# A graph attention layer with a feed-forward layer: GpSimd takes each pair of weight chunks ahead of the V split of the same round, and ScalarE takes one chunk behind the exponentials

## The chip, the cores and the metric

The kernel runs on one core of one Trainium2 chip. The metric is the time of the whole kernel on the device in microseconds (us). The engines are TensorE (PE in the profile; PEld are its weight loads), VectorE (DVE), ScalarE (ACT), GpSimd (POOL) and the queue that issues transfers (SP). Each runs its own list of instructions strictly in order and meets the others only through semaphores.

## The reference, cut to what matters

The graph has 384 nodes of 1024 features, and attention has 16 heads of width 64. Everything is float32.

```python
q = x @ wq.T + bq;  k = x @ wk.T + bk;  v = x @ wv.T + bv
q2 = (q @ wiq.T + biq).reshape(N, H, D).transpose(1, 0, 2)
k2 = (k @ wik.T + bik).reshape(N, H, D).transpose(1, 0, 2)
v2 = (v @ wiv.T + biv).reshape(N, H, D).transpose(1, 0, 2)
scores = jnp.einsum('hnd,hmd->hnm', q2, k2) * scale + mask[None]
attn = jax.nn.softmax(scores, axis=-1)
out = jnp.einsum('hnm,hmd->hnd', attn, v2)
out = out.transpose(1, 0, 2).reshape(N, OUT_F)
x = x + out @ wo.T + bo          # x was normalised ahead of the layer
x = x + ffn(layernorm(x))        # quantised gate, up and down projections
```

The change touches the stage that computes `q2`, `k2`, the scores, the softmax and `out`, pair of heads by pair of heads, and the start of `out @ wo.T`.

## The kernel before

**Weights.** Each float32 operand is split into a high and a low part, and each product is three matmuls (`passes`, L619): high by high, high by low, low by high. The weights come as 56 chunks of 128 x 1024. A chunk is loaded by SP into one of two places of `stage` (chunk number modulo 2). ScalarE copies its high part into `ring[0]` (`high`, L441) and raises `w_high`; GpSimd subtracts that from the staged chunk and writes the low part into `ring[1]` (`low`, L361), in four instructions of 128 x 256, and raises `w_low`. The ring has four places. TensorE waits for `w_low` of a chunk in `begin`, and raises `w_used` behind it. SP loads chunk c as soon as the low part of chunk c-2 is done, since that frees its place in `stage`.

Chunks 32 to 47 are the inner projections of q and k, one chunk for each and for each of eight pairs of heads (the text calls a pair a unit, u = 0 to 7). Chunks 48 to 55 are `wo`. Chunks 52 to 55 don't go into the ring but into areas that have come free: `spare_high` (L447) and `spare_low` (L384) make their parts, the low one in one instruction.

**A unit.** TensorE makes the scores (`score`, L722), VectorE scales them, adds the mask and takes each row's extreme (`masked`, L1109), which raises `greatest_in`; ScalarE takes the exponential (`exps`, L515); VectorE divides (`normalise`, L1122); TensorE turns the probabilities (`turn_probs`, L734); ScalarE and VectorE take their high and low parts out of PSUM (`probs_high`, L451, and `probs_low`, L941); and TensorE multiplies them by V (`weigh`, L619 with the tiles PT and VZ), once for each of the two heads h of the unit.

**The V split.** `weigh(u, h)` needs the high and low part of V for this head, in `VZ[h]`. There is one such buffer for each h. GpSimd writes it in `pair_v(u)`: for each h a cast (L393) and a subtraction (L396), 128 x 192 elements each. Ahead of the cast it waits for `o_full`, which tells that the head h of the unit before has been weighed. Behind the subtraction it raises `vp_low`, and `weigh(u, h)` waits until that counts 2u + h + 1.

**The round.** TensorE's list for u = 0 to 4 is: `score(u + 1)`; the projection with chunk 37 + 2u; `weigh(u, 1)`; `turn_probs(u + 1)` for both heads; the projection with chunk 38 + 2u; `weigh(u + 1, 0)`. ScalarE's is: `exps(u + 1)`, `k_high`, `o_take`, `probs_high(u + 1)`, then the high parts of chunks 39 + 2u and 40 + 2u, then `q_high`. Behind these rounds follow units 6 and 7, in which `output` (the product with `wo`) fills the places of the projections: `turn_probs(6)`, `output` with chunks 48 and 49, `weigh(6, 0)`, `score(7)` around `output` with chunk 50, `weigh(6, 1)`, `output` with chunks 52 and 53, `turn_probs(7)`, and so on. This part is called the tail below.

Of the kernel before, what the change touches and what calls it, by code (L numbers as in the profile page):

```python
# [39 lines left out]
RING = 4  # L40
STAGE = 2
PIECES = [slice(q * C // 4, (q + 1) * C // 4) for q in range(4)]
CV, CIV, CQ, CK, CPAIR, CO = 0, 8, 16, 24, 32, 48
# [13 lines left out]
def gnn_ffn(nc, x, weights, biases, bias_o, edge_cols, edge_rows, edge_w, clips,  # L57
            w_gate_up, w_down, key_rows, down_scale_row, out):
    with ExitStack() as ctx:
# [97 lines left out]
        def wo_chunk(c):  # L157

            if c < RING:
                return [ring[i][:, c, :] for i in range(2)]  # L160
            area, at_c = (QT, (c - RING) * C) if c < 7 else (AT, 0)
            return [area[i][:, :, :].rearrange("p k n -> p (k n)")[:, at_c:at_c + C] for i in range(2)]
# [173 lines left out]
        @block.gpsimd  # L336
        def _(pool):
            pool.memset(ident[:, :], 0.0).then_inc(consts, 1)
            pool.memset(wide[:, :], 0.0).then_inc(consts, 1)
            pool.memset(tri[:, :], 1.0).then_inc(consts, 1)  # L340
            pool.memset(ones[:, :], 1.0).then_inc(consts, 1)
            for w in range(4):
                ins = pool.memset(kinds[:, w:w + 1], float(w))
            ins.then_inc(consts, 1)
            pool.wait_ge(consts, 5)
            pool.affine_select(out=ident[:, :], in_=ident[:, :], compare_op=ALU.not_equal, fill=1.0,
                               base=0, pattern=[[-1, P]], channel_multiplier=1).then_inc(consts, 1)
            pool.affine_select(out=wide[:, 2 * P:3 * P], in_=wide[:, 2 * P:3 * P], compare_op=ALU.not_equal,
                               fill=1.0, base=0, pattern=[[-1, P]], channel_multiplier=1).then_inc(consts, 1)

            pool.affine_select(out=tri[:, :], in_=tri[:, :], compare_op=ALU.is_ge,
                               fill=0.0, base=-1, pattern=[[1, P]], channel_multiplier=-1).then_inc(consts, 1)
            pool.iota(iota_i, pattern=[[1, N]], base=0, channel_multiplier=0).then_inc(consts, 1)

            pool.iota(code_e[:, :], pattern=[[4, EC]], base=CODE_LOW + 127,
                      channel_multiplier=0).then_inc(consts, 1)

            def low(c, slot):
                pool.wait_ge(w_high, c + 1)
                for piece in PIECES:  # L360
                    ins = pool.tensor_tensor(ring[1][:, slot, piece], stage[:, slot % STAGE, piece],  # L361
                                             ring[0][:, slot, piece].bitcast(F32), ALU.subtract)
                ins.then_inc(w_low, 1)

            for c in range(CIV):
                low(c, c % RING)

                if c == 2:
                    pool.wait_ge(bc_in, 16)
                    pool.wait_ge(y_ready, NT)  # L370
                if c >= 2:
                    m, hf = (c - 2) // 2, c % 2
                    cs = slice(hf * HC, (hf + 1) * HC)
                    pool.tensor_tensor(X[:, m, cs], X[:, m, cs], bo_bc[:, cs], ALU.add).then_inc(bo_added, 1)  # L374
            with pool.Fori(0, 6) as i:
                for j in range(4):
                    low(4 * i + (CIV + j), j)
            for c in range(CPAIR, CPAIR + 4):
                low(c, c % RING)

            def spare_low(c):
                pool.wait_ge(w_high, c + 1)
                high, low_part = wo_chunk(c - CO)
                pool.tensor_tensor(low_part, stage[:, c % STAGE, :], high.bitcast(F32), ALU.subtract).then_inc(w_low, 1)  # L384

            pool.wait_ge(vz_clear, 1)

            def pair_v(u):

                for h, r in enumerate(ROWS):  # L390
                    if u:
                        pool.wait_ge(o_full, 2 * u + h - 1)
                    pool.tensor_copy(VZ[h][0][:, :, r], V2[:, :, u * P + h * D:u * P + h * D + D]).then_inc(vp_high, 1)  # L393
                    pool.wait_ge(vp_high, 2 * u + h + 1)
                    pool.sem_inc(vp_seen, 1)
                    pool.tensor_tensor(VZ[h][1][:, :, r], V2[:, :, u * P + h * D:u * P + h * D + D],  # L396
                                       VZ[h][0][:, :, r].bitcast(F32), ALU.subtract).then_inc(vp_low, 1)

            pair_v(0)
            for c in range(CPAIR + 4, 39):  # L400
                low(c, c % RING)
            for u in range(5):
                pair_v(u + 1)
                for c in (39 + 2 * u, 40 + 2 * u):
                    low(c, c % RING)
            low(49, 1)
            pair_v(6)
            low(50, 2)
            low(51, 3)
            spare_low(52)  # L410
            pair_v(7)
            for c in range(53, CHUNKS):
                spare_low(c)

            for t in range(0, 2 * NT, 2):
                pool.wait_ge(d_scaled, t + 1)
                pool.tensor_tensor(X[:, t // 2, 0:HC], X[:, t // 2, 0:HC], V2[:, t // 2, 0:HC], ALU.add  # L417
                                   ).then_inc(y_out[0], 1)
# [3 lines left out]
        def _(act):  # L422
# [20 lines left out]
            def spare_high(c):  # L443

                act.wait_ge(stage_in[c % STAGE], 16 * (c // 2 + 1))
                act.wait_ge(w_used, RING + (CO if c == CHUNKS - 1 else CO - 1))
                act.activation(wo_chunk(c - CO)[0], stage[:, c % STAGE, :], ACT.Copy).then_inc(w_high, 1)  # L447
# [28 lines left out]
            with act.Fori(0, 2) as i:  # L476
                for j in range(4):
                    high(2 * i + ((CIV + AHEAD + j) // 2), 4 * i + (CIV + AHEAD + j), (j + AHEAD) % RING)
                    if j == 3:
                        act.wait_ge(w_used, 4 * i + (RING + CIV + 4))  # L480
                        act.wait_ge(ffn_q, 4 * i + (4 + 2))
                        for m in range(NT):
                            act.activation(V2[:, m, bass.ds(i * HC, HC)], PS[:, INNER_V[m], :], ACT.Copy  # L483
                                           ).then_inc(acc_free, 1)
                    act.wait_ge(ffn_full, 4 * i + (j + 1))
                    if j < IT:
                        i0, iw = I_TILES[j]
                        act.activation(guT[:, :, bass.ds(I_F * i + i0, iw)], gu_ps[:, :, 0:iw], ACT.Copy)
                    for t, (_, iw) in enumerate(I_TILES):
                        ins = act.activation(wdT[0:iw, t, bass.ds(4 * P * i + j * P, P)], dn_ps[0:iw, t, :], ACT.Copy)  # L490
                    ins.then_inc(ffn_evac, 1)
# [20 lines left out]
            def exps(p, h):  # L512
                act.wait_ge(greatest_in, 2 * p + h + 1)
                for m in range(NT):
                    ins = act.activation(SM[h][:, m, :], SM[h][:, m, :], ACT.Exp, scale=-1.0,  # L515
                                         bias=smx[:, 0, h * NT + m:h * NT + m + 1],
                                         accum_out=smx[:, 2, h * NT + m:h * NT + m + 1])
                ins.then_inc(exp_done, 1)

            def o_take(u):  # L520
                act.wait_ge(o_full, 2 * u + 2)
                act.activation(XT[0][:, u, :], PS[:, OUT, 0:N], ACT.Identity,
                               bias=bias[:, BIAS_IV + u:BIAS_IV + u + 1]).then_inc(o_high, 1)
# [5 lines left out]
            def pair_high(c):  # L529
                high(c // 2, c, c % RING)  # L530
# [26 lines left out]
            probs_high(6, 1)  # L557
            pair_high(50)
            pair_high(51)
            spare_high(52)  # L560
            exps(7, 0)
            exps(7, 1)
            o_take(6)
            spare_high(53)
            probs_high(7, 0)
# [22 lines left out]
            for i, (_, iw) in enumerate(I_TILES):  # L588
                act.wait_ge(gu_full, i + 1)
                act.activation(sig[0:iw, i, :], PS[0:iw, GATE[i], 0:N], ACT.Sigmoid,  # L590
                               scale=wsc[0:iw, 2, i:i + 1]).then_inc(sig_ready, 1)

            act.wait_ge(h_scale, 1)
            for i, (_, iw) in enumerate(I_TILES):
                act.activation(hid[0:iw, i, :], hid[0:iw, i, :], ACT.Copy,
                               scale=gmx[0:iw, 12:13]).then_inc(ht_ready, 1)
# [707 lines left out]
```

## Time and profile before

| | us |
|---|---|
| median of three runs | 413.4 |
| lowest and highest | 410.36 and 414.94 |
| the profiled execution, on the device | 410.36 |
| its span, first to last instruction | 408.4 |
| TensorE busy | 361.4 (88%) |
| VectorE busy | 267.3 (65%) |
| GpSimd busy | 201.8 (49%) |
| ScalarE busy | 170.3 (42%) |
| mean granted TensorE clock | 0.961 |

The profiled execution is the fastest of the three. Its span is 2.0 us shorter than its time. A granted clock of 1.00 is TensorE's 2.4 GHz and 0.50 is 1.2 GHz.

### The profile page before, as it was taken

What the parts mean: (1) busy time and instruction counts of PE and PEld (TensorE: products, weight loads), DVE (VectorE), ACT (ScalarE), POOL (GpSimd) and SP (SyncE); (2) the same over time, 40 slices, a digit from 0 to 9 for tenths busy, and PEclk for the clock granted to TensorE, in tenths of its full rate; (3) what the DMA queues carried; (4) which work ended last, traced back from release to release, by engine and by line L of the source; (5) the groups of instructions that cost most, each with busy time, mean ns of one, the idle gap of its engine ahead of it and who ended that gap; (6) DMA issues with size and microseconds to landing.
All of it is one profiled execution on the core that took longest, in us unless ns stands there. A gap on an engine that the chain in (4) does not pass through costs nothing.

```text
span 408.4 us, 6439 instructions
## 1 busy us (share of the span) xinstructions
PE 361.4 (88%) x2064; PEld 311.8 (76%) x2065; DVE 267.3 (65%) x622; ACT 170.3 (42%) x331; POOL 201.8 (49%) x270
## 2 busy tenths in 40 slices
PE   0869989697899999999997999999999949995973
PEld 0769977575677777999997999999999738883531
DVE  4998699977677865543417466676576653396377
ACT  2521335253722122324336485585585454224530
POOL 2695997446253424387880624625628663100003
PEclk9987999899999999999999999999999998997887
DMA  8354675553331121233431203113113230100004
GB/s 296 135 193 143 233 258 204 193 180 133 100 102 53 53 101 51 79 115 116 150 110 52 93 11 104 55 51 103 54 52 110 97 120 39 49 2 0 2 0 154
DMA packets 14212, 42.32 MB, mean 104 GB/s; under 512 B 1908, under 2 KB 3180, under 8 KB 14188
## 3 DMA queue, kind: packets, MB, share of 16 engines
q1 hardware_dynamic: 13254, 40.80, 29.5%
q10 hardware_dynamic: 934, 1.22, 0.8%
q8 instruction: 13, 0.21, 0.2%
q14 instruction: 11, 0.09, 0.1%
HBM read 40.41 MB, written 1.61 MB: 103 GB/s over the span
## 4 chain that ended last, share of the span: by engine, by line
PE 64%; POOL 14%; issue 7%; DVE 6%; DMA 4%; ACT 3%; SPq 0%; ACTq 0%; POOLq 0%; DVEq 0%
PE PS L619 47%; POOL ring L361 12%; PE PS L694 6%; PE PS L734 4%; PE PS L722 3%; DMA stage<-in_weights 3%; PE PS L882 2%; POOL QT L384 1%; DMA V<-in_w_down 1%; PE PS L842 1%; POOL X L374 1%; DVE X L1245 1%; DVE V L1242 1%; ACT scratch L515 1%; ACT ring L441 1%
## 5 line engine op out<-in xcount | busy, mean ns | idle before, releaser
L361 POOL TENSOR_TENSOR ring<-stage,ring 128x256 fp32r<-128x256 f32 x208 | 162.6, 813 | 110.8 <-ACT ring L441 110.8
L619 PE MATMUL PS<-XT,ring 128*128 128x384 f32 x576 | 119.3, 353 | 5.3 <-issue 5.1
L619 PEld LDWEIGHTS PS<-XT,ring 128*128 128x128 f32 x576 | 102.7, 193 | 9.8 <-issue 6.3
L441 ACT ACTIVATE ring<-stage 128x1024 fp32r<-128x1024 f32 x52 | 54.6, 1070 | 11.7 <-DMA stage<-in_weights 11.6
L515 ACT ACTIVATE scratch<-scratch,smx 128x384 f32<-128x384 f32 x48 | 28.9, 603 | 19.6 <-DVE smx L1109 19.6
L619 PE MATMUL PS<-ring,AT 128*128 128x512 f32 x144 | 35.8, 403 | 0.7 <-ACT V L483 0.7
L619 PE MATMUL PS<-QT,ring 128*128 128x384 f32 x192 | 36.3, 344 | 0.0
L619 PE MATMUL PS<-AT,ring 128*128 128x384 f32 x192 | 35.2, 338 | 0.0
L694 PE MATMUL PS<-scratch 128*128 128x384 bf16 x156 | 34.4, 330 | 0.0
L619 PEld LDWEIGHTS PS<-AT,ring 128*128 128x128 f32 x192 | 33.1, 188 | 1.5 <-issue 1.5
L619 PEld LDWEIGHTS PS<-QT,ring 128*128 128x128 f32 x192 | 33.9, 192 | 0.3 <-issue 0.2
L619 PEld LDWEIGHTS PS<-ring,AT 128*128 128x128 f32 x144 | 27.3, 194 | 6.3 <-ACT V L483 0.8
L1109 DVE CUSTOM_DVE_ANT_0 scratch<-PS,scratch 128x384 f32<-128x384 f32 x48 | 24.2, 555 | 11.1 <-PE PS L722 11.1
L417 POOL TENSOR_TENSOR X<-X,V 128x512 f32<-128x512 f32 x3 | 3.8, 1263 | 53.3 <-DVE V L1242 53.3
L467 ACT ACTIVATE AT<-PS,bias 128x384 f32 x16 | 9.3, 582 | 45.4 <-PE PS L619 45.4
L619 PE MATMUL PS<-PT,VZ 128*128 128x384 f32 x144 | 27.8, 336 | 0.0
L1048 DVE TENSOR_SCALAR scratch<-iota,ecol 128x384 bf16<-128x384 f16 x52 | 24.3, 468 | 5.1 <-PE PS L661 2.5
L941 DVE TENSOR_TENSOR PT<-PS,PT 128x384 fp32r<-128x384 f32 x48 | 23.2, 547 | 6.7 <-ACT PT L451 6.6
L619 PEld LDWEIGHTS PS<-PT,VZ 128*128 128x128 f32 x144 | 25.2, 188 | 0.5 <-issue 0.2
L451 ACT ACTIVATE PT<-PS 128x384 fp32r<-128x384 f32 x48 | 19.8, 503 | 8.2 <-PE PS L734 7.7
L1050 DVE TENSOR_SCALAR scratch<-iota,ecol 128x384 bf16<-128x384 f16 x52 | 22.8, 438 | 0.0
L467 ACT ACTIVATE QT<-PS,bias 128x384 f32 x8 | 4.7, 581 | 43.4 <-PE PS L619 43.4
(176 smaller groups left out, 502.0 us busy)
## 6 DMA issues: line engine op xcount, KB each, us to landing
stage<-in_weights SPq DMA_DIRECT2D x56, 512.0 KB, 3.3
scratch<-key_rows SPq DMA_DIRECT2D x8, 448.0 KB, 4.2
V<-in_w_gate_up SPq DMA_DIRECT2D x5, 512.0 KB, 4.5
out<-X SPq DMA_DIRECT2D x6, 256.0 KB, 2.1
V<-in_w_down SPq DMA_DIRECT2D x6, 176.0 KB, 4.8
X<-in_x SPq DMA_DIRECT2D x2, 512.0 KB, 5.5
X<-in_x ACTq DMA_DIRECT2D x1, 512.0 KB, 5.1
guT<-in_bias_o ACTq DMA_DIRECT2D x1, 512.0 KB, 7.5
```

Of the source, the lines that this page charges most:

```text
L361: ins = pool.tensor_tensor(ring[1][:, slot, piece], stage[:, slot % STAGE, piece], ring[0][:, slot, piece].bitcast(F32), ALU.subtract)
L441: act.activation(ring[0][:, slot, :], stage[:, slot % STAGE, :], ACT.Copy).then_inc(w_high, 1)
L451: act.activation(dst, PS[:, bank, 0:N], ACT.Copy).then_inc(t_high, 1)
L467: act.activation(dst[0][:, bass.ds(4 * i + j, 1), :].rearrange("p k n -> p (k n)"), PS[:, PROJ + j % 2, 0:N], ACT.Identity, bias=bias[:, b ...
L515: ins = act.activation(SM[h][:, m, :], SM[h][:, m, :], ACT.Exp, scale=-1.0, bias=smx[:, 0, h * NT + m:h * NT + m + 1], accum_out=smx[:, 2, ...
L619: ins = pe.matmul(outs, lhs[a], rhs[b], start=start and n == 0, stop=stop and n == 2, skip_group_check=True)
L694: ins = pe.matmul(PS[:, ACC + s, 0:N], onehot[:, slot, 0, s * P:(s + 1) * P], onehot[:, slot, 1, :], start=False, stop=False, skip_group_c ...
L734: ins = pe.transpose(PS[:, turn_bank(u, h, m), n * P:(n + 1) * P], SM[h][:, n, m * P:(m + 1) * P], ident[:, :])
L941: dve.tensor_tensor(low, PS[:, bank, 0:N], high.bitcast(F32), ALU.subtract).then_inc(t_low, 1)
L1048: dve.tensor_scalar(onehot[:, s, 0, :], iota[:, :], ecol[:, SRC, bass.ds(e, 1)], ecol[:, VAL, bass.ds(e, 1)], ALU.is_equal, ALU.mult)
L1050: dve.tensor_scalar(onehot[:, s, 1, :], iota[:, :], ecol[:, DST, bass.ds(e, 1)], None, ALU.is_equal).then_inc(oh_ready, 1)
L1109: ins = dve.tensor_tensor_reduce(SM[h][:, m, :], PS[:, score_bank(p, h, m), 0:N], mask[:, m, :], -SCALE, 3e38, ALU.add, ALU.min, smx[:, 0, ...
```

## The change

Two lists are written in another order; no instruction is added or taken away, and the wait values stay as they were.

On GpSimd, `pair_v(u + 1)` for u = 0 to 4 stood ahead of the low parts of chunks 39 + 2u and 40 + 2u, and now stands behind them. `pair_v(6)` stood behind chunk 49, and now stands behind chunk 50. `pair_v(7)` stays behind chunk 52. On ScalarE, the high part of chunk 52 stood ahead of both `exps` of unit 7, and now stands behind them.

```diff
             pair_v(0)
-            for c in range(CPAIR + 4, 39):
+            for c in range(CPAIR + 4, 48):
                 low(c, c % RING)
-            for u in range(5):
-                pair_v(u + 1)
-                for c in (39 + 2 * u, 40 + 2 * u):
-                    low(c, c % RING)
+                if c % 2 == 0 and c >= 40:
+                    pair_v((c - 38) // 2)
+            low(48, 0)
+            pair_v(5)
             low(49, 1)
+            low(50, 2)
             pair_v(6)
-            low(50, 2)
             low(51, 3)
             spare_low(52)
             pair_v(7)
...
             pair_high(50)
             pair_high(51)
-            spare_high(52)
             exps(7, 0)
             exps(7, 1)
+            spare_high(52)
             o_take(6)
```

GpSimd at the first round. L361 are low parts (four instructions to a chunk), L393 and L396 the two steps of the V split for one head. The rows at the top are the end of `pair_v(0)`, those at the bottom the start of `pair_v(1)`.

```order
 L393 CAST VZ<-V 128x3x64
 L396 TENSOR_TENSOR VZ<-V,VZ 128x3x64
-L361 TENSOR_TENSOR ring<-stage,ring 128x256 x12
+L361 TENSOR_TENSOR ring<-stage,ring 128x256 x20
 L393 CAST VZ<-V 128x3x64
 L396 TENSOR_TENSOR VZ<-V,VZ 128x3x64
```

The three chunks 36 to 38 between the two units have become five, 36 to 40. From there on every `pair_v` stands two chunks later than it did, up to `pair_v(5)`.

GpSimd at the start of the tail, from the end of `pair_v(5)` to the start of `pair_v(7)`. L384 is the low part of chunk 52.

```order
 L393 CAST VZ<-V 128x3x64
 L396 TENSOR_TENSOR VZ<-V,VZ 128x3x64
-L361 TENSOR_TENSOR ring<-stage,ring 128x256 x12
+L361 TENSOR_TENSOR ring<-stage,ring 128x256 x8
 L393 CAST VZ<-V 128x3x64
 L396 TENSOR_TENSOR VZ<-V,VZ 128x3x64
 L393 CAST VZ<-V 128x3x64
 L396 TENSOR_TENSOR VZ<-V,VZ 128x3x64
-L361 TENSOR_TENSOR ring<-stage,ring 128x256 x8
+L361 TENSOR_TENSOR ring<-stage,ring 128x256 x4
 L384 TENSOR_TENSOR QT<-stage,QT 128x1024
```

Between units 5 and 6 stood chunks 47, 48 and 49; now there are 49 and 50. Between units 6 and 7 stood 50, 51 and 52; now there are 51 and 52.

ScalarE in the tail. L441 are the high parts of chunks 50 and 51, L447 those of chunks 52 and 53, L515 the exponentials of unit 7, L522 is `o_take(6)`.

```order
 L451 ACTIVATE PT<-PS 128x384 x6
 L441 ACTIVATE ring<-stage 128x1024 x2
+L515 ACTIVATE scratch,smx<-scratch,smx 128x384 x6
 L447 ACTIVATE QT<-stage 128x1024
-L515 ACTIVATE scratch,smx<-scratch,smx 128x384 x6
 L522 ACTIVATE XT<-PS,bias 128x384
 L447 ACTIVATE QT<-stage 128x1024
```

The high part of chunk 52 now stands behind six exponentials. TensorE's, VectorE's and SP's lists are the same as before.

## Rows read from the trace of the kernel before

**Rows 1.** TensorE's waits, 232 to 345 us: total us, times, longest.

```profile
PE PS L619 <- POOL QT L384: 5.3, 2, 3.5
```

**Rows 2.** TensorE in time, one round: start, us, line, tiles, count [idle before].

```profile
237.51 1.73 PE L619 MATMUL PS<-PT,VZ 128*128 128x384 f32 x9
239.08 2.13 PE L734 MATMUL PS<-ident,scratch 128*128 128x128 f32 x18
240.96 4.43 PE L619 MATMUL PS<-QT,ring 128*128 128x384 f32 x24
245.23 1.72 PE L619 MATMUL PS<-PT,VZ 128*128 128x384 f32 x9
```

**Rows 3.** GpSimd in time, the same round.

```profile
239.31 0.34 POOL L393 CAST VZ<-V 128x192 fp32r<-128x192 f32 x1 [5.92 <-PE PS L619]
...
243.17 5.60 POOL L361 TENSOR_TENSOR ring<-stage,ring 128x256 fp32r<-128x256 f32 x8 [2.74 <-ACT ring L441]
248.71 0.34 POOL L393 CAST VZ<-V 128x192 fp32r<-128x192 f32 x1
249.23 0.59 POOL L396 TENSOR_TENSOR VZ<-V,VZ 128x192 fp32r<-128x192 f32 x1 [0.18 <-POOL VZ L393]
```

**Rows 4.** ScalarE in time, the same round.

```profile
239.76 2.39 ACT L451 ACTIVATE PT<-PS 128x384 fp32r<-128x384 f32 x6
241.98 2.06 ACT L441 ACTIVATE ring<-stage 128x1024 fp32r<-128x1024 f32 x2
```

**Rows 5.** GpSimd's waits, 232 to 345 us.

```profile
POOL VZ L393 <- PE PS L619: 25.5, 5, 5.9
```

**Rows 6.** TensorE in time, the tail.

```profile
318.33 3.00 PE L619 MATMUL PS<-ring,XT 128*128 128x512 f32 x12
321.16 1.75 PE L619 MATMUL PS<-PT,VZ 128*128 128x384 f32 x9
...
330.02 1.63 PE L619 MATMUL PS<-QT,XT 128*128 128x512 f32 x6 [1.78 <-POOL QT L384]
335.13 2.50 PE L619 MATMUL PS<-QT,XT 128*128 128x512 f32 x6 [3.48 <-POOL QT L384]
```

**Rows 7.** GpSimd in time, the tail.

```profile
315.09 0.48 POOL L393 CAST VZ<-V 128x192 fp32r<-128x192 f32 x1
315.75 0.60 POOL L396 TENSOR_TENSOR VZ<-V,VZ 128x192 fp32r<-128x192 f32 x1 [0.18 <-POOL VZ L393]
...
327.61 2.36 POOL L384 TENSOR_TENSOR QT<-stage,QT 128x1024 fp32r<-128x1024 f32 x1 [1.79 <-ACT QT L447]
```

**Rows 8.** ScalarE in time, the tail.

```profile
326.47 1.06 ACT L447 ACTIVATE QT<-stage 128x1024 fp32r<-128x1024 f32 x1 [5.37 <-DMA stage<-in_weights]
327.44 0.60 ACT L515 ACTIVATE scratch<-scratch,smx 128x384 f32<-128x384 f32 x1
...
331.02 0.56 ACT L522 ACTIVATE XT<-PS,bias 128x384 fp32r<-128x384 f32 x1
```

**Rows 9.** VectorE in time, the last score tile of head 0, unit 7.

```profile
327.14 0.08 DVE L1109 DVE_READ_ACCUMULATOR2_ANT smx<- 128x1 f32 x1
```

**Rows 10.** Busy time by stretch: its length, PE busy (count), ..., granted clock, DMA share, GB/s.

```profile
28.50:32.00 3.50, 1.95 (x6) 1.98 (x7) 3.46 (x8) 0.00 (x0) 3.50 (x5) 0.50 0.42 145
32.00:35.80 3.80, 3.80 (x14) 3.80 (x14) 3.48 (x6) 0.00 (x0) 1.84 (x2) 0.57 0.36 82
...
73.00:76.40 3.40, 0.30 (x2) 0.00 (x0) 3.26 (x11) 0.00 (x0) 1.57 (x3) 0.98 0.71 230
76.40:79.70 3.30, 3.18 (x17) 2.71 (x18) 3.16 (x6) 1.91 (x5) 0.00 (x0) 0.51 0.75 262
...
98.50:100.30 1.80, 0.01 (x1) 0.01 (x1) 1.80 (x3) 0.00 (x0) 1.80 (x3) 1.00 0.00 0
100.30:103.00 2.70, 2.70 (x21) 2.32 (x22) 1.43 (x5) 1.89 (x5) 0.52 (x1) 1.00 0.37 108
...
335.80:339.00 3.20, 3.20 (x13) 2.71 (x12) 0.17 (x1) 0.54 (x2) 0.00 (x0) 0.50 0.51 164
```

## The prediction, made before the changed kernel ran

> **What bounds the kernel now.** I first asked the view of waits who makes TensorE wait in the stage that the change touches, from 232 us to 345 us. It shows two waits of 5.3 us in all, both for the low part of a `wo` chunk in the tail [rows 1]. In the rounds TensorE waits for nobody. So time is gained there only if TensorE gets less work, which this change doesn't do, and everything that arrives late for TensorE lengthens the kernel. TensorE's row in time gives the steady round [rows 2]: `turn_probs` begins at 239.08 us and ends at 240.96, the projection with the even chunk takes 4.27 us, and `weigh(u + 1, 0)` begins at 245.23. Call the end of `turn_probs` T; this `weigh` starts at T + 4.27.
>
> Then I read GpSimd and ScalarE in the same round. ScalarE takes the turned probabilities out (six copies from 239.76), and only then copies the high parts of the next two chunks, from 241.98 [rows 4]. GpSimd makes their low parts from 243.17, which is T + 2.21, and is through with them at 248.71, 5.54 us later, where it casts V [rows 3]. The tempting row is GpSimd's largest wait: 25.5 us in five casts of V that wait for TensorE to have weighed the unit before [rows 5]. Behind the last cast shown there (239.31 plus some 1 us) GpSimd was idle again for 2.74 us, and what ended that was ScalarE's high part [rows 3]. So the five long waits held back no low part. They were spent before the next chunk could have been touched.
>
> **The rounds.** Before, `pair_v(u + 1)` for head 0 stood ahead of these two chunks, and was long done; even its head 1 was cast at 239.31, T - 1.65 [rows 3]. Now it stands behind them. ScalarE's list in the rounds is unchanged, so the low parts still begin at T + 2.21: moving them ahead of the V split gains them nothing. They end at 248.71, T + 7.75. The cast and the subtraction end at 249.23 + 0.59 = 249.82, T + 8.86 [rows 3]. `weigh(u + 1, 0)` must wait for that, where before it began at T + 4.27: a wait of 8.86 - 4.27 = 4.59 us, and I take 4.6 with the semaphore. Nothing covers it, since TensorE's list has `score(u + 2)` behind this `weigh`, and it can't go past. The split of head 1 follows within 1.1 us and is needed 8 us later. That the work behind is late shifts the next T by as much, and the next low parts with it, because ScalarE's copies hang on T. So it does not average out but comes in each round: five times, u = 0 to 4, for units 1 to 5, which is 5 x 4.6 = 23.0 us.
>
> A second term is TensorE's clock, which the stretches by busy time show [rows 10]. From 73.00 to 76.40 TensorE did 0.30 us of work, and from 76.40 to 79.70 it was granted 0.51, the level of 1.2 GHz. Around 28.5 us the work came back at 0.50 (1.95 us of it, then 3.80 at 0.57). In the tail an idle stretch of 3.48 us [rows 6] is followed by 3.20 us at 0.50. A single idle stretch of 1.8 us, 98.50 to 100.30, left the clock at 1.00. The new waits of 4.6 us are longer than each stretch that was followed by the low level, so I expect it in every round. A low stretch of 3.20 us with TensorE busy throughout does 1.6 us of full-speed work and so costs 1.6 us. The nearest row on the other side is the start of the kernel, with 5.75 us of work at the low level, which costs about half of it, 2.9 us. Below, the cost can be 0 if the clock holds. I take 1.6, since two of the three places had that length: 5 x 1.6 = 8.0 us.
>
> On the clock the Trainium skill ("TensorE: Matmul & The Clock Gate", "HAM oscillation — how this bites in real kernels") describes exactly such a loop, in which a wait ahead of every tile makes every tile start at the low clock again. By that the sum keeps the term of 8.0 us; no round of the kernel before has such a wait, so no row confirms the repetition.
>
> **The tail.** Let T now be the end of `turn_probs(6)`, 318.33 us before. Chunk 50 behaves as a chunk of the rounds: its low part begins at T + 2.2 and takes 2.8 (half of the pair's 5.54 to 5.60 [rows 3]), to T + 5.0. `pair_v(6)`, which was done before, now follows it: head 0 took from 315.09 to 315.75 + 0.60, 1.26 us [rows 7], so it is there at T + 6.3. TensorE has `output` with chunks 48 and 49 as cover, to T + 2.83 (321.16) [rows 6]. The wait is 3.4 us, as long as those after which the clock fell, so 3.4 + 1.6 = 5.0 us.
>
> From `weigh(6, 0)` (W, 321.16 before) I follow chunk 52. Before, its high part ran on ScalarE at 326.47, ahead of the exponentials, and its low part from 327.61 to 329.97 let TensorE go on at 330.02, W + 8.86 [rows 6 to 8]. Now the six exponentials come first. They need the extremes of head 0, there at 327.22, W + 6.06 [rows 9], and take 3.58 us (327.44 to 331.02 [rows 8]). The high part then takes W + 9.7 to W + 10.75, and the low part (0.1 us later, 2.36 us [rows 7]) ends at W + 13.2. That is 4.4 us later than W + 8.86. `pair_v(7)` and the low part of chunk 53 follow on GpSimd as before, and TensorE's second wait, for chunk 53 at 335.13, moves by the same 4.4 us. The exponentials gain 1 us by the swap, but `turn_probs(7)` stands behind `output` with chunk 53 in TensorE's list, so nobody uses it. The transfers of chunks 52 and 53 start when the low parts of 50 and 51 are done, and are not last here: that of chunk 52 starts at T + 5.0, 1.3 us ahead of `weigh(6, 0)`, and has until W + 9.7. The stalls around chunks 52 and 53 were long enough before to bring the low clock, so no clock term is added: 4.4 us.
>
> **The sum.** 23.0 + 8.0 + 5.0 + 4.4 = 40.4 us. One small thing goes off: before, ScalarE waited for chunk 49 with `exps(6)` behind it, and that chunk lands early enough now; I give it 0.3 us. So 40.1 us, and against the profiled execution's 410.36 us (span 408.4) that is 450.5 us. That execution is the lowest of three, whose median is 413.4; I round up to 451 and leave the rest of this difference to the upper end. From no change a measurement of this kernel can tell about 1%.
>
> **The rivals.**
>
> *The clock holds.* If the short loops of waits cost no clock, five rounds cost 23.0, the tail 3.4 + 4.4, less 0.3: 30.5 us, or 441 us. Against it speaks that every idle stretch of 3.2 us or more above was followed by the low level. Chance 0.08. The Trainium skill ("TensorE: Matmul & The Clock Gate", "What's actually happening") says that the ramp penalty is under 1% of a typical kernel's span, which would be this rival or at most 4 us above it. The trace before already has a mean clock of 0.961 without such a loop, so I keep the rows' price.
>
> *The clock stays low for longer after each wait.* With 2.9 us instead of 1.6 at six places: 30.5 + 17.4 = 47.9 us, or 458 us. For it speaks the start of the kernel, where the low level lasted through 7 us [rows 10]; against it that there work was slow in coming back, while here it runs densely. Chance 0.08.
>
> *Not slower: the low parts come early and the V split is covered.* If the V splits' waits on TensorE (25.5 us [rows 5]) were what held the low parts back, removing them would let the low parts start before T. The point from which it decides: the split of head 0 must end by 245.23, so with 1.11 us for it and 5.54 for the two chunks the low parts must start by 238.6, 4.6 us earlier than 243.17. Then the rounds cost nothing, the tail can at best lose its two waits, and the time is 405 to 411 us. Against it: the high parts they subtract run at 241.98, behind copies that need `turn_probs` [rows 4], and their place in ScalarE's list isn't moved. Chance 0.02. The order shown with the change rules out that the change doesn't do what it says.
>
> *Only the rounds stall.* If chunk 52 in the tail is not last, because what TensorE loses ahead of it has already covered the exponentials, the 4.4 us vanish: 446 us. The arithmetic above counts from `weigh(6, 0)`, which shifts both, so I don't believe it; chance 0.05, within the range.
>
> **How the numbers follow.** The forecast has 0.75, the clock holding 0.08, the longer low level 0.08, rounds alone 0.05, not slower 0.02, something unseen 0.02. The forecast's own range is 446 to 456, from one or two rounds with 0 or 2.9 us of clock cost and from the 4.5 us between the runs before. The range that reaches to both clock rivals is 440 to 460. Slower by over 1% holds every case but the last two and half of the unseen: 0.97. Within 1% has 0.015, faster 0.015.
>
> **What would show it.** In the profile of the changed kernel GpSimd's wait for TensorE ahead of the V casts (25.5 us in five) should be gone, and GpSimd should still wait for ScalarE's high part ahead of each pair of low parts. TensorE should have a new group of waits, L619 on VZ of L396, six of them, five of 4.6 us and one of 3.4. Each round should be 4.6 + 1.6 = 6.2 us longer. The granted clock should be at 0.5 for about 3 us in each round, where it was 1.00. In the tail the low part of chunk 52 should end 13.2 us behind the start of `weigh(6, 0)`. I am wrong if these waits are shorter than 4 us, which would mean that the low parts start earlier than T + 2.2 or run faster, or if the clock behaves otherwise.

## The result, and the profile after

The changed kernel takes 454.4 us in the median of four runs (453.5 to 455.4); the kernel before takes 414.1 us (410.4 to 414.9). The ratio is 1.099, with a 95% interval of 1.092 to 1.107: slower, by some 40 us. The profiled execution took 452.42 us with a span of 450.4 us, against 410.36 and 408.4 before. That is 42.1 us more on a forecast of 40.1.

First the view of TensorE's waits from 232 us to the end of the tail, which answers [rows 1]:

```profile
PE PS L619 <- POOL VZ L396: 25.2, 6, 4.4
PE PS L619 <- POOL QT L384: 7.8, 2, 6.3
```

The first row is new. Six times TensorE waits for the second step of the V split. The second row has grown from 5.3 us. GpSimd's view of waits over the same stretch has lost the row of [rows 5], the 25.5 us of V casts that wait for TensorE, and this one is left at its top:

```profile
POOL ring L361 <- ACT ring L441: 79.6, 6, 15.0
```

GpSimd waits before each pair of chunks, and for nothing but ScalarE. Read alone, the lost row of 25.5 us would look like a success.

One round in time, on TensorE (answers to [rows 2]; the columns are start, length, line, tiles, count, and the idle time before with what ended it):

```profile
240.25 2.13 PE L734 MATMUL PS<-ident,scratch 128*128 128x128 f32 x18
242.13 4.44 PE L619 MATMUL PS<-QT,ring 128*128 128x384 f32 x24
250.99 3.25 PE L619 MATMUL PS<-PT,VZ 128*128 128x384 f32 x9 [4.42 <-POOL VZ L396]
254.17 1.97 PE L722 MATMUL PS<-K,Q 64*128 64x384 f32 x18
...
263.79 4.43 PE L619 MATMUL PS<-QT,ring 128*128 128x384 f32 x24
272.64 3.25 PE L619 MATMUL PS<-PT,VZ 128*128 128x384 f32 x9 [4.42 <-POOL VZ L396]
275.81 2.96 PE L722 MATMUL PS<-K,Q 64*128 64x384 f32 x18
```

on GpSimd (answers to [rows 3]):

```profile
244.35 5.54 POOL L361 TENSOR_TENSOR ring<-stage,ring 128x256 fp32r<-128x256 f32 x8 [10.39 <-ACT ring L441]
249.84 0.34 POOL L393 CAST VZ<-V 128x192 fp32r<-128x192 f32 x1
250.35 0.59 POOL L396 TENSOR_TENSOR VZ<-V,VZ 128x192 fp32r<-128x192 f32 x1 [0.18 <-POOL VZ L393]
```

and on ScalarE (answers to [rows 4]):

```profile
240.93 2.39 ACT L451 ACTIVATE PT<-PS 128x384 fp32r<-128x384 f32 x6
243.16 2.06 ACT L441 ACTIVATE ring<-stage 128x1024 fp32r<-128x1024 f32 x2
```

With T = 242.13, the low parts begin at T + 2.22 (before: T + 2.21), the V split of head 0 is done at 250.35 + 0.59 = 250.94, T + 8.81, and `weigh` begins at 250.99, T + 8.86. In all five rounds this last distance is 8.85 or 8.86 us, where it was 4.27. The wait shown, 4.42, is less than the 4.59 by which `weigh` is late, because the profile shows the last matmul of a group to a modelled end (the group of 24 is shown as 4.43 us long, but without a wait the next one starts 4.27 us behind it). The `weigh` itself, nine matmuls, lasts 3.25 us instead of 1.72, and in the second round shown the scores are slow as well (2.96 us, against 1.97 in the first and 1.84 in the kernel before).

What makes them slow is in the view of stretches (length, TensorE's busy time and count, the other engines, then granted clock, share of DMA and GB/s; answers to [rows 10]):

```profile
246.60:251.00 4.40, 0.01 (x1) 0.01 (x1) 0.62 (x1) 0.58 (x1) 4.22 (x8) 1.00 0.33 119
251.00:254.70 3.70, 3.70 (x13) 3.26 (x15) 0.00 (x0) 0.00 (x0) 0.82 (x2) 0.54 0.39 142
...
268.20:272.60 4.40, 0.02 (x1) 0.00 (x0) 0.62 (x1) 0.58 (x1) 4.22 (x8) 0.87 0.36 119
272.60:278.60 6.00, 5.96 (x27) 5.38 (x27) 0.88 (x3) 0.00 (x0) 0.87 (x2) 0.52 0.26 87
...
355.40:358.50 3.10, 0.02 (x2) 0.01 (x1) 0.00 (x0) 0.07 (x1) 2.92 (x6) 1.00 0.00 0
358.50:362.00 3.50, 3.50 (x23) 2.96 (x24) 0.76 (x3) 0.00 (x0) 3.32 (x6) 1.00 0.42 150
```

After each of the five waits the clock is at the low level: for 3.3 to 3.7 us of work in the first, third and fifth round, for 6.0 us in the second and fourth (the first two are shown). After the wait of 3.1 us ahead of `weigh(6, 0)` it isn't.

The tail on TensorE (answers to [rows 6]):

```profile
352.39 3.02 PE L619 MATMUL PS<-ring,XT 128*128 128x512 f32 x12
358.49 1.84 PE L619 MATMUL PS<-PT,VZ 128*128 128x384 f32 x9 [3.08 <-POOL VZ L396]
...
371.96 2.93 PE L619 MATMUL PS<-QT,XT 128*128 128x512 f32 x6 [6.30 <-POOL QT L384]
376.38 2.93 PE L619 MATMUL PS<-QT,XT 128*128 128x512 f32 x6 [1.50 <-POOL QT L384]
```

and on ScalarE and GpSimd (answers to [rows 7, 8]):

```profile
364.68 0.62 ACT L515 ACTIVATE scratch<-scratch,smx 128x384 f32<-128x384 f32 x1 [9.20 <-DVE smx L1109]
...
368.29 1.04 ACT L447 ACTIVATE QT<-stage 128x1024 fp32r<-128x1024 f32 x1
...
369.40 2.50 POOL L384 TENSOR_TENSOR QT<-stage,QT 128x1024 fp32r<-128x1024 f32 x1 [7.14 <-ACT QT L447]
```

The exponentials now stand in front, and wait 9.20 us for the scores of unit 7. These come as far behind `weigh(6, 0)` as before: the exponentials start 6.19 us behind it, and the extremes they need were there after 6.06 us. The high part of chunk 52 begins when the last of them ends, and its low part is done at 369.40 + 2.50 = 371.90, 13.4 us behind the start of `weigh(6, 0)`.

### The profile page after: what moved, and what is told of

It is laid out like the page before. It is cut to its first block, busy times and chain, and to the rows that moved or that the text cites. A ratio compares the mean times of both kernels' runs of the same rounds, so it can differ in the third digit from the quotient of the medians.

```text
span 450.4 us, 6440 instructions
## 1 busy us (share of the span) xinstructions
PE 374.3 (83%) x2065; PEld 320.1 (71%) x2065; DVE 268.6 (60%) x622; ACT 170.4 (38%) x331; POOL 200.8 (45%) x270
## 4 chain that ended last, share of the span: by engine, by line
PE 56%; POOL 21%; ACT 8%; issue 7%; DVE 5%; DMA 3%; SPq 0%; ACTq 0%; POOLq 0%; DVEq 0%
PE PS L619 41%; POOL ring L361 17%; PE PS L694 6%; PE PS L722 4%; ACT PT L451 3%; ACT ring L441 2%; DMA stage<-in_weights 2%; ACT scratch L515 2%; PE PS L842 2%; PE PS L882 2%; DMA V<-in_w_down 1%; PE PS L734 1%; POOL QT L384 1%; POOL VZ L396 1%; POOL X L374 1%
## 5 line engine op out<-in xcount | busy, mean ns | idle before, releaser
L361 POOL TENSOR_TENSOR ring<-stage,ring 128x256 fp32r<-128x256 f32 x208 | 163.4, 818 | 173.2 <-ACT ring L441 173.1
L441 ACT ACTIVATE ring<-stage 128x1024 fp32r<-128x1024 f32 x52 | 54.6, 1070 | 11.8 <-DMA stage<-in_weights 11.7
L619 PE MATMUL PS<-PT,VZ 128*128 128x384 f32 x144 | 35.3, 400 | 25.2 <-POOL VZ L396 25.2
L515 ACT ACTIVATE scratch<-scratch,smx 128x384 f32<-128x384 f32 x48 | 28.9, 604 | 61.2 <-DVE smx L1109 61.2
L619 PEld LDWEIGHTS PS<-PT,VZ 128*128 128x128 f32 x144 | 30.8, 229 | 27.6 <-POOL VZ L396 27.2
L619 PE MATMUL PS<-ring,AT 128*128 128x512 f32 x144 | 34.8, 395 | 0.4 <-ACT V L483 0.4
L1050 DVE TENSOR_SCALAR scratch<-iota,ecol 128x384 bf16<-128x384 f16 x52 | 22.8, 438 | 0.0
L619 PE MATMUL PS<-QT,XT 128*128 128x512 f32 x54 | 16.0, 450 | 7.8 <-POOL QT L384 7.8
```

The lines of the kernel that those rows point to most:

```text
L441: act.activation(ring[0][:, slot, :], stage[:, slot % STAGE, :], ACT.Copy).then_inc(w_high, 1)
L619: ins = pe.matmul(outs, lhs[a], rhs[b], start=start and n == 0, stop=stop and n == 2, skip_group_check=True)
L1050: dve.tensor_scalar(onehot[:, s, 1, :], iota[:, :], ecol[:, DST, bass.ds(e, 1)], None, ALU.is_equal).then_inc(oh_ready, 1)
```

## The experiments

Executions of one kernel differ by some 5 us (before: 409 to 415 us), and in the ten traces the stage in question begins anywhere between 214.0 and 219.5 us, though the lists ahead of it are the same. So beside the times I give the length of the stage in each profiled execution. It runs from the start of the projection with chunk 35, which stands ahead of `turn_probs(0)`, to the start of the group of 18 matmuls of `output` behind `weigh(7, 1)`. In the kernel before that is 215.02 to 348.94, 133.9 us; in the changed one 216.64 to 390.62, 174.0 us, 40.1 us more.

| kernel | median, us | ratio to before (95%) | stage, us |
|---|---|---|---|
| changed | 454.4 | 1.099 (1.092 to 1.107) | 174.0 |
| 1: ScalarE's part alone | 416.5 | 1.014 (1.009 to 1.018) | 137.6 |
| 2: GpSimd's part alone | 450.1 | 1.094 (1.089 to 1.098) | 170.8 |
| 3: changed, waits filled with matmuls | 442.6 | 1.075 (1.070 to 1.080) | 164.1 |
| 4: V split between the two chunks | 421.0 | 1.025 (1.017 to 1.033) | 143.4 |
| 5: head 1's split alone behind them | 414.1 | 1.002 (0.998 to 1.007) | 133.2 |
| 6: changed, high parts early | 421.9 | 1.021 (1.015 to 1.027) | 141.8 |
| 7: high parts early, tail in a new order | 405.7 | 0.982 (0.978 to 0.987) | 128.2 |
| 8: as 7, the first two as before | 405.8 | 0.986 (0.979 to 0.992) | 128.5 |

Each ratio is against executions of the kernel before that ran alongside, whose median lay between 411.9 and 414.2 us. A median of one row and one of another can be compared to some 2 us only; the stages compare more closely.

**1. ScalarE's part alone.**

```diff
-            spare_high(52)
             exps(7, 0)
             exps(7, 1)
+            spare_high(52)
```

> Only ScalarE's part of the change: the high part of chunk 52 behind both exponentials of unit 7; GpSimd's list as in the kernel before. Theory (the high part is late by the exponentials): the low part of chunk 52 ends 13.2 us behind the start of weigh(6, 0) instead of 8.9, that of chunk 53 some 4 us later than before, so 4 to 4.5 us slower, ratio 1.010. Rival (what TensorE waits for there is the transfer of the chunk, so the swap is hidden): no change, ratio 1.000.

The ratio gives 3.7 to 7.5 us, the stage 3.7 us. TensorE's tail in time:

```profile
320.12 1.75 PE L619 MATMUL PS<-PT,VZ 128*128 128x384 f32 x9
...
333.50 2.93 PE L619 MATMUL PS<-QT,XT 128*128 128x512 f32 x6 [6.30 <-POOL QT L384]
337.92 2.93 PE L619 MATMUL PS<-QT,XT 128*128 128x512 f32 x6 [1.49 <-POOL QT L384]
```

`output` with chunk 52 begins 13.38 us behind `weigh(6, 0)` instead of 8.86. With chunk 53 it is 17.80 against 13.97, 3.8 us later: GpSimd makes `pair_v(7)` a little faster here, where ScalarE and VectorE are idle beside it. The theory holds, with 3.7 us in the stage for the 4 to 4.5 expected; the transfer did not hide the swap.

**2. GpSimd's part alone**: the diff of the changed kernel without its lines on ScalarE.

> Only GpSimd's part of the change; ScalarE's list as in the kernel before. Theory: all five round waits of 4.4 to 4.6 us with their clock cost (some 33 us) and the wait of 3.3 us at weigh(6, 0) stay, and the term of 4 us around chunk 52 is gone or nearly so, since chunk 52 is then ready about 6.2 us behind the start of weigh(6, 0), ahead of TensorE. Chunk 53 becomes the last, at about 13.7 us behind it, as before. Time 447 to 450 us. Rival (ScalarE's swap is no part of the loss once GpSimd's order has made TensorE late): the same time as with both parts, 452 to 455 us.

450.1 us, at the upper end of what the theory gave (447 to 450), and a stage 3.2 us shorter than the changed one. The rows of TensorE's tail show why not more:

```profile
361.86 1.86 PE L619 MATMUL PS<-PT,VZ 128*128 128x384 f32 x9 [3.08 <-POOL VZ L396]
...
368.88 1.55 PE L619 MATMUL PS<-QT,XT 128*128 128x512 f32 x6
375.66 2.93 PE L619 MATMUL PS<-QT,XT 128*128 128x512 f32 x6 [5.22 <-POOL QT L384]
```

Chunk 52 is there in time. Chunk 53 comes 13.80 us behind `weigh(6, 0)` (before: 13.97), because its high part still stands behind the exponentials. Of the 40.1 us of the changed kernel GpSimd's part alone brings 36.9, ScalarE's alone 3.7: the two hardly touch each other.

**3. The waits filled with matmuls.**

```diff
             def weigh(u, h):
-                pe.wait_ge(vp_low, 2 * u + h + 1)
                 if u and h == 0:
                     pe.wait_ge(o_low, u)
+                    if u < 6:
+                        for _ in range(24):
+                            pe.matmul(PS[:, OUT, 0:N], wide[:, 0:P], wide[:, 0:N], start=True, stop=True)
+                pe.wait_ge(vp_low, 2 * u + h + 1)
```

> The changed kernel with 24 matmuls of 384 columns more in TensorE's list in each of the five rounds, ahead of its wait for the V split; their result is overwritten. They last about 4 us, so they fill the wait of 4.4 us and don't make weigh start later. Theory (a wait costs 4.6 us and then the low clock some 2 us): the waits stay as they are in the list but are short, the granted clock stays 1.00 in all five rounds, each round is 20.0 us long, and the kernel is about 10 us faster than the changed one, 442 to 445 us. Rival (what is lost beyond the waits is not the clock but late operands of the softmax chain): no gain, 452 to 455 us.

442.6 us, 1.075 against 1.099: more work for TensorE, and 10 us less time. TensorE in time at the first wait, and then the first two rounds as stretches, with the clock third from the end:

```profile
246.95 4.08 PE L744 MATMUL PS<-wide 128*128 128x384 bf16 x24
251.54 1.84 PE L619 MATMUL PS<-PT,VZ 128*128 128x384 f32 x9 [0.52 <-POOL VZ L396]
253.31 1.84 PE L722 MATMUL PS<-K,Q 64*128 64x384 f32 x18
```

```profile
242.67:262.79 20.12, 19.60 (x129) 17.10 (x128) 10.11 (x31) 9.54 (x25) 7.32 (x12) 1.00 0.16 53
262.79:282.94 20.15, 19.63 (x129) 17.13 (x128) 10.11 (x31) 9.54 (x25) 7.32 (x12) 1.00 0.15 53
```

`weigh` still begins 8.87 us behind T, but at full speed, and all five rounds are 20.1 us long with a granted clock of 1.00. In the changed kernel they are 21.6 to 22.7. From 242.67 to 343.32 they last 100.65 us together, against 110.3 in the changed kernel. So the clock term is shown apart from the wait: 9.6 us in the five rounds.

**4. A smaller dose.**

```diff
             for u in range(5):
+                low(39 + 2 * u, (39 + 2 * u) % RING)
                 pair_v(u + 1)
-                for c in (39 + 2 * u, 40 + 2 * u):
-                    low(c, c % RING)
+                low(40 + 2 * u, (40 + 2 * u) % RING)
```

> The kernel before, but with the V split of unit u + 1 between the low parts of the two chunks of its round instead of ahead of both. A smaller dose: weigh(u + 1, 0) can start 6.1 us behind the end of turn_probs instead of 4.3. Theory: five waits of 1.8 us, after which the clock stays 1.00 as it did after 1.8 us in the kernel before: 9 us slower, about 422 us for a kernel before of 413. Rival (every wait costs the low clock as well): 1.6 to 2 us more in each round, about 430 us. Rival (the V split isn't what TensorE waits for): no change.

421.0 us for a kernel before of 411.9; the stage is 9.4 us longer. A wait and the stretches around it:

```profile
247.76 1.83 PE L619 MATMUL PS<-PT,VZ 128*128 128x384 f32 x9 [1.68 <-POOL VZ L396]
```

```profile
246.00:247.70 1.70, 0.08 (x1) 0.00 (x0) 0.62 (x1) 0.58 (x1) 1.52 (x4) 1.00 0.00 0
247.70:251.30 3.60, 3.54 (x28) 3.04 (x28) 0.80 (x3) 0.00 (x0) 3.42 (x7) 1.00 0.41 146
```

`weigh` begins 6.12 us behind T, 1.85 later than before, and five times that is 9.2 us. After this short wait the clock stays at 1.00, and all five rounds are 17.4 us long (15.4 before), so the second term is absent. Both rivals are out.

**5. Head 1's V split alone behind the low parts.**

```diff
             for u in range(5):
-                pair_v(u + 1)
+                pair_v(u + 1, (0,))
                 for c in (39 + 2 * u, 40 + 2 * u):
                     low(c, c % RING)
+                pair_v(u + 1, (1,))
```

> The kernel before, but with the V split of head 1 alone behind the two low parts, that of head 0 ahead of them as before. Theory: head 1 is ready 8.9 us behind the end of turn_probs and needed 12 us behind it, so TensorE waits for nothing new; GpSimd's waits for TensorE ahead of the V casts (25.5 us in five) go away and the time is the same, ratio 1.000, since no low part could start earlier. Rival (these waits held back the low parts and with them the transfers): the low parts start up to 2.7 us earlier and the tail gets faster by 1 to 3 us.

The time is that of the kernel before. GpSimd's waits from 228 to 310 us (its low parts are at L361 and ScalarE's high parts at L443 of this kernel):

```profile
POOL ring L361 <- ACT ring L443: 39.9, 5, 9.2
```

Its 25.5 us of waits for TensorE are gone. They turned into longer waits for ScalarE (39.9 us, where the kernel before has 13.7 over the same stretch) and gave nothing back. This is the half of the change that does no harm, and it is worth nothing.

**6. The changed kernel with the high parts early.**

```diff
             for u in range(-1, 5):
+                pair_high(39 + 2 * u)
+                pair_high(40 + 2 * u)
                 exps(u + 1, 0)
...
                 probs_high(u + 1, 1)
-                pair_high(39 + 2 * u)
-                pair_high(40 + 2 * u)
                 q_high(u + 3)
```

> The changed kernel, but in each round ScalarE copies the high parts of chunks 39 + 2u and 40 + 2u ahead of the exponentials instead of behind the turned probabilities. Theory (GpSimd's new order costs only because ScalarE's high parts come late): the low parts start some 8 us ahead of the end of turn_probs, the V split of head 0 is done ahead of weigh, all five round waits and the low clock after them vanish, and only the tail's terms stay: 416 to 420 us. Rival (the order costs in itself, for instance because the high parts in front delay the exponentials): rounds longer than 15.4 us, and over 425 us.

421.9 us, 2 us above the range that the theory gave and below the 425 of the rival. The rounds are as the theory says, without a wait, 15.4 us long and at a clock of 1.00. So GpSimd's new order costs nothing there once its input comes early. On GpSimd:

```profile
250.59 5.74 POOL L361 TENSOR_TENSOR ring<-stage,ring 128x256 fp32r<-128x256 f32 x8 [6.62 <-ACT ring L441]
256.28 0.47 POOL L393 CAST VZ<-V 128x192 fp32r<-128x192 f32 x1
256.93 0.60 POOL L396 TENSOR_TENSOR VZ<-V,VZ 128x192 fp32r<-128x192 f32 x1 [0.18 <-POOL VZ L393]
```

The T of this round is 259.92, so the low parts now begin 9.3 us ahead of it and the split of head 0 is done 2.4 us ahead. What I had missed stands at the start of the stage, ahead of `turn_probs(0)`, and in the tail:

```profile
225.52 3.50 PE L734 MATMUL PS<-ident,scratch 128*128 128x128 f32 x18 [3.76 <-DVE scratch L1122]
...
327.65 2.46 PE L619 MATMUL PS<-PT,VZ 128*128 128x384 f32 x9 [3.12 <-POOL VZ L396]
```

In the kernel before, TensorE waited 1.85 and 0.59 us for the first probabilities, with nothing to cover the softmax; two high parts ahead of `exps(0)` make that 3.76 us. And the wait of 3.12 us in the tail, as long as in the changed kernel, is followed here by a slow `weigh` (2.46 us against 1.84): this time the clock fell, to a mean of 0.63 from 327.6 to 332.2.

**7. A version meant to beat both**: the early high parts of 6, and in the tail:

```diff
             pair_high(49)
+            pair_high(50)
             exps(6, 0)
             exps(6, 1)
             k_high(7)
             o_take(5)
+            pair_high(51)
             probs_high(6, 0)
             probs_high(6, 1)
-            pair_high(50)
-            pair_high(51)
+            spare_high(52)
+            spare_high(53)
             exps(7, 0)
             exps(7, 1)
-            spare_high(52)
             o_take(6)
-            spare_high(53)
+            spare_high(54)
             probs_high(7, 0)
             probs_high(7, 1)
-            spare_high(54)
             spare_high(55)
```

for ScalarE, behind the rounds, and for GpSimd

```diff
             spare_low(52)
+            spare_low(53)
             pair_v(7)
-            for c in range(53, CHUNKS):
+            for c in range(54, CHUNKS):
```

> A version meant to beat both: GpSimd's new order and the early high parts in the rounds, and in the tail the high parts of chunks 50 and 51 as soon as the ring has a place, those of 52 and 53 ahead of the exponentials of unit 7, that of 54 ahead of the turned probabilities, and GpSimd's V split of unit 7 behind the low part of chunk 53. Theory: the two waits of TensorE for chunks 52 and 53 (5.3 us) and the low clock behind them (1.6 us) go, 405 to 409 us in the median, ratio 0.984. Rival (the transfers of chunks 52 and 53 or the exponentials become last): within 1% of the kernel before.

405.7 us, 1.8% below the kernel before and 49 us below the changed one, with the changed one's order of low parts and V splits kept in the rounds. The gain is in the tail: from the end of `turn_probs(6)` to the end of the stage it takes 23.3 us instead of 30.6. TensorE has no wait left there (the file's lines are shifted by one here):

```profile
329.41 1.83 PE L620 MATMUL PS<-PT,VZ 128*128 128x384 f32 x9
331.08 2.92 PE L620 MATMUL PS<-QT,XT 128*128 128x512 f32 x12
333.90 1.20 PE L735 MATMUL PS<-ident,scratch 128*128 128x128 f32 x9
```

Whether GpSimd's old order in the rounds would be as fast with these early high parts was not run.

**8. As 7, with the high parts of chunks 37 and 38 where they were.**

```diff
             for u in range(-1, 5):
-                pair_high(39 + 2 * u)
-                pair_high(40 + 2 * u)
+                if u >= 0:
+                    pair_high(39 + 2 * u)
+                    pair_high(40 + 2 * u)
...
+                if u < 0:
+                    pair_high(37)
+                    pair_high(38)
                 q_high(u + 3)
```

> The fast version (early high parts and the new tail), but with the high parts of chunks 37 and 38 behind the turned probabilities of unit 0, as in the kernel before. In the two kernels with early high parts TensorE waited 3.8 us ahead of turn_probs(0), against 1.9 + 0.6 us in the kernel before. Theory (the two copies of 1 us each stand ahead of the first exponentials, which are on the path there): that wait is back at 1.9 + 0.6 us, the rounds and the tail stay without waits, and the kernel is 1.3 to 2 us faster than the fast version: 403.5 to 405.5 us, ratio 0.979. Rival (the longer wait has another cause, or the later chunks 37 and 38 make the first round late): no faster, ratio 0.982 or more.

No faster than 7. The wait moved instead of going:

```profile
221.40 1.20 PE L739 MATMUL PS<-ident,scratch 128*128 128x128 f32 x9 [1.85 <-DVE scratch L1127]
...
240.91 1.21 PE L739 MATMUL PS<-ident,scratch 128*128 128x128 f32 x9 [1.72 <-DVE scratch L1127]
242.44 1.20 PE L739 MATMUL PS<-ident,scratch 128*128 128x128 f32 x9 [0.32 <-DVE scratch L1127]
```

The wait ahead of `turn_probs(0)` is back to its old length, as the theory said, and a new one stands ahead of `turn_probs(1)`, which is the second half of the rival. ScalarE's rows fit the following cause. The high parts of chunks 39 and 40 stand ahead of `exps(1)`, and wait for the transfers of these chunks, which start only when the low parts of 37 and 38 are done:

```profile
233.23 1.06 ACT L442 ACTIVATE ring<-stage 128x1024 fp32r<-128x1024 f32 x1 [2.67 <-DMA stage<-in_weights]
236.12 1.06 ACT L442 ACTIVATE ring<-stage 128x1024 fp32r<-128x1024 f32 x1 [1.82 <-DMA stage<-in_weights]
```

## Why the prediction came out, step by step

The forecast was 451 us against 454.4 measured, and the profiled execution 450.5 against 452.4. The terms, over the 40.1 us by which the stage has grown:

| term | predicted, us | measured, us |
|---|---|---|
| five waits for the V split | 23.0 | 22.9 |
| low clock behind them | 8.0 | 10.3 |
| wait ahead of `weigh(6, 0)` | 3.4 | 3.3 |
| low clock behind it | 1.6 | 0 |
| chunk 52 behind the exponentials | 4.4 | 4.6 |
| chunk 53 behind that | 0 | -0.7 |
| wait of `exps(6)` for chunk 49 | -0.3 | -0.3 |

**The waits** are right to 0.1 us each, since every link between T and the V split was in [rows 2 to 4] and none depends on what TensorE does in between. Experiment 4 shows the dose (one chunk ahead of the split instead of two, 1.85 us a round), experiment 6 a split that is early enough to cost nothing, and experiment 5 that the long waits in [rows 5] held back nothing. The rival "not slower" is excluded in the changed kernel by the low parts at T + 2.22.

**The clock in the rounds was mis-sized.** The step "a low stretch of 3.20 us with TensorE busy throughout costs 1.6 us", taken for all five rounds, failed in the second and fourth, where 6.0 us of work ran at the low level. The five rounds took 110.3 us (242.13 to 352.39). Five rounds of 15.41 with the late start of 4.59 each would be 100.0, so the clock cost 10.3 us, 2.05 a round: 1.65 in three and 2.65 in two. That lies between the 1.6 I took and the 2.9 of the upper bound. Experiment 3 takes this term out: its five rounds are 9.6 us shorter and its whole stage 9.9. The rival that the clock holds is excluded by this, and the one with 2.9 us at all six places by the three rounds at 1.65. That a wait ahead of every tile brings the low clock in every tile, as the Trainium skill ("TensorE: Matmul & The Clock Gate", "HAM oscillation — how this bites in real kernels") describes, the trace confirms for all five rounds, and experiment 4 adds that five waits of 1.68 us do not.

**The clock behind `weigh(6, 0)` failed.** I took "as long as those after which the clock fell" for certain. The wait was 3.08 us and the clock stayed at 1.00. Four kernels have this wait. In the changed one and in experiment 2 (3.08 us each) `weigh` took 1.84 and 1.86 us; in experiments 3 and 6 (3.15 and 3.12 us) it took 2.15 and 2.46. So waits of 3.08 to 3.15 us had either outcome, and 0 and 1.6 should both have stood as the price. No run tells whether the difference of 0.07 us in length decides, or where in time the wait falls. That a single wait's length is not the whole of it could be seen in the kernel before, in a place that the prediction left out: two waits of 1.85 and 0.59 us ahead of `turn_probs(0)`, with 1.2 us of work between them, are followed by 3.2 us at 0.50 (stretches, columns as above):

```profile
221.20:223.00 1.80, 1.21 (x10) 0.97 (x10) 1.32 (x5) 1.80 (x6) 0.00 (x0) 1.00 0.00 0
223.00:226.20 3.20, 3.20 (x13) 3.20 (x14) 3.20 (x7) 2.17 (x5) 0.00 (x0) 0.50 0.00 0
```

The misses of +2.3 and -1.6 on the clock and of -0.7 on chunk 53 cancelled. That the sum is right to 0.1 us is luck; that it is near 40 is not, since the waits alone are 31 of it.

**The tail** came nearly as worked out: the low part of chunk 52 ended 13.4 us behind `weigh(6, 0)` (forecast 13.2), and experiment 1 shows this term alone. I had said that the second wait moves by the same 4.4 us. It moved by 3.9 (17.89 against 13.97), because `pair_v(7)` runs faster here, where ScalarE and VectorE don't work beside it: 2.14 us from its start to that of the next low part, against 2.70 before. The rival that only the rounds stall is excluded by experiment 1.

Within the stage two small things cancel, 0.4 us more behind the start of chunk 53, whose `output` runs at the low clock throughout (2.93 us against 2.50), and 0.45 us less ahead of the first T. Outside it lie 1.9 us, 1.6 of them ahead of the stage, where the two kernels have the same lists.

## What to carry to other kernels

An engine's longest wait is worth only what comes behind it: here 25.5 us of GpSimd's waits were spent before the next chunk's input existed, and removing them gave nothing (experiment 5), while the work that they had stood beside became TensorE's wait. Before an order is changed, count for each moved step the time from its input to its consumer, and move the producer first: with ScalarE's high parts moved ahead the same GpSimd order stopped costing in the rounds, and with the tail reordered as well the kernel became 1.8% faster than the one before. Price a repeated wait on TensorE with the clock behind it, and keep both prices where the traces show either outcome.

## What the runs showed that was not expected

The clock cost of equal waits was not equal. Five waits of 4.4 us, 21.6 to 22.7 us apart, cost 1.65, 2.65, 1.65, 2.65 and 1.65 us in turn. In the long ones the clock was already at the low level when work came back (mean 0.87 over the idle stretch of 268.2 to 272.6 us, and 0.50 in its last microsecond, against 1.00 over that of 246.6 to 251.0). Experiment 2 shows the same pattern, with rounds of 21.6, 22.8, 21.6, 22.8 and 21.6 us. What decides between the two in a given round was not tried.

GpSimd's V split took 0.34 + 0.59 us where it ran alone, and up to 0.48 + 0.82 us beside ScalarE's exponentials and VectorE's work in the tail before. Experiment 2's trace speaks against ScalarE: there `pair_v(7)` ran beside the exponentials of unit 7, ahead of VectorE's divisions (L1122), and took 0.34 + 0.60 us for each head. Each slow one in the tail of the kernel before overlaps with these divisions, but not each one that overlaps is slow, and no run moves the divisions alone.
